# One causal attention layer and six attention nodes on eight cores: row sums totalled on VectorE, score scale folded into queries and keys, causal layer and prologue reordered

**Trace summary.** How to read it: one execution, slowest core, us unless ns; L and a number is a source line. 1 busy time by engine, 2 the same in 40 slices (tenths; PEclk the granted TensorE clock), 3 DMA queues, 4 the chain that set the end, 5 groups by cost and what they waited for, 6 DMA issues and landing times.

```text
span 4930.4 us, 69258 instructions; the slowest of 8 cores (4900.7 to 4930.4 us)
## 1 busy us (share of the span) xinstructions
PE 4388.0 (89%) x20019; PEld 1854.3 (38%) x20019; DVE 2157.9 (44%) x4417; ACT 2598.4 (53%) x2678; POOL 159.5 (3%) x178
## 2 busy tenths in 40 slices
PE   3777779999999999999999998999999999999993
PEld 2322223433434334344334443344443343444431
DVE  2255555044541444523445424445334454245547
ACT  1256564366751667701667414677216675147773
POOL 1000000000000000000000000000000000000003
PEclk8789999999999999999999999999999999999997
DMA  6100013400215102136002153020240022300014
GB/s 120 39 1 1 1 18 66 62 14 14 39 37 86 26 14 44 22 86 87 14 16 38 47 95 57 13 46 5 69 70 13 16 37 56 86 5 5 5 31 145
DMA packets 190871, 202.74 MB, mean 41 GB/s; under 512 B 131910, under 2 KB 132086, under 8 KB 189944
## 3 DMA queue, kind: packets, MB, share of 16 engines
q0 software_dynamic: 45520, 91.24, 12.1%
q1 hardware_dynamic: 145000, 107.08, 8.1%
HBM read 234.98 MB, written 54.53 MB: 59 GB/s over the span
## 4 chain that ended last, share of the span: by engine, by line
PE 72%; DVE 11%; issue 7%; ACT 6%; DMA 2%; DVEq 1%; SPq 0%; ACTq 0%; POOL 0%; POOLq 0%
PE pt L511 12%; PE pt L587 10%; PE pt L487 10%; PE pt L627 9%; PE pt L438 8%; PE pt L430 7%; PE pt L639 5%; ACT att L844 5%; PE pt L693 3%; DVE kh L1084 3%; DVE stat L1095 2%; PE pt L518 2%; DVE prs L1114 2%; PE pt L614 2%; PE pt L684 1%
## 5 line engine op out<-in xcount | busy, mean ns | idle before, releaser
L844 ACT ACTIVATE att<-pt,negM,scal 128x1024 bf16<-128x1024 f32 x1536 | 1766.7, 1200 | 464.5 <-PE pt L587 363.4
L1114 DVE TENSOR_TENSOR prs<-att 128x512 bf16<-128x512 bf16 x1536 | 649.4, 423 | 1335.5 <-PE pt L639 721.2
L587 PE MATMUL pt<-qh,kh 128*128 128x512 bf16 x3072 | 915.2, 380 | 109.5 <-ACT att L844 106.9
L627 PE MATMUL pt<-att,slots 128*128 128x512 bf16 x3072 | 916.2, 380 | 8.6 <-issue 6.9
L639 PE MATMUL pt<-prs,ones_sq 128*128 128x512 bf16 x1536 | 581.5, 380 | 6.3 <-ACT lnt L813 1.2
L587 PEld LDWEIGHTS pt<-qh,kh 128*128 128x128 bf16 x3072 | 271.0, 97 | 507.8 <-issue 305.9
L627 PEld LDWEIGHTS pt<-att,slots 128*128 128x128 bf16 x3072 | 299.0, 98 | 377.1 <-issue 21.2
L430 PE MATMUL pt<-slots,wx 128*128 128x512 bf16 x1792 | 434.9, 387 | 0.0
L844 ACT ACTIVATE att<-pt,negM 128x1024 bf16<-128x1024 f32 (+1 forms) x320 | 296.4, 989 | 136.1 <-PE pt L581 87.8
L487 PE MATMUL pt<-wu,slots 128*128 128x512 bf16 x1280 | 323.1, 415 | 45.3 <-ACT slots L866 34.1
L438 PE MATMUL pt<-slots,ksl 128*128 128x512 bf16 x1536 | 359.5, 379 | 0.0
(11 more groups left out here) (164 smaller groups left out, 3495.1 us busy)
## 6 DMA issues: line engine op xcount, KB each, us to landing
slots<-n_sp SPq DMA_DIRECT2D x40, 512.0 KB, 13.2
wv<-fWe POOLq DMA_DIRECT2D x24, 512.0 KB, 18.3
wx<-fWq POOLq DMA_DIRECT2D x24, 512.0 KB, 11.4
wu<-fWv POOLq DMA_DIRECT2D x24, 512.0 KB, 14.9
wu<-fWo POOLq DMA_DIRECT2D x24, 512.0 KB, 10.9
n_sp<-slots SPq DMA_DIRECT2D x24, 512.0 KB, 2.6
wek_sp<-fWe POOLq DMA_DIRECT2D x5, 2048.0 KB, 30.8
wv<-fWk POOLq DMA_DIRECT2D x20, 512.0 KB, 10.8
```

The costliest lines, as they stand in the source:

```text
L587: m = t.matmul(out[:, r * 512:(r + 1) * 512], kh[:, hb * T + kc * 128:hb * T + (kc + 1) * 128], qh[:, qb * QW:(qb + 1) * QW], start=True, ...
L627: m = t.matmul(pO[ui % 2], sl(Aof[tag], kc * 1024 + h * 128, 128), a[:, r * 512:(r + 1) * 512], start=(kc == 0), stop=(kc == 15))
L844: exd.tell(s.activation(a, src, AF.Exp, bias=negM[:, ui % 2:ui % 2 + 1], scale=sc), (u, p))
L1114: prd.tell(v.tensor_tensor(prs[:, (i % 3) * QW:(i % 3 + 1) * QW], a[:, 0:QW], a[:, QW:2 * QW], ALU.add), it)
```

**Starting point.**

| what | value |
|---|---|
| time, median of 3 | 4938.52 us (4938.36 to 4947.13) |
| the profiled execution's own time | 4931.93 us |
| its span, slowest core | 4930.4 us |
| busy: PE, DVE, ACT | 4388.0, 2157.9, 2598.4 us |
| share of the chain that ended last: PE, DVE, issue, ACT | 72%, 11%, 7%, 6% |
| stretch 200 to 700 us (causal layer): PE, DVE, ACT busy, granted clock | 386.83, 253.53, 285.41 us, 0.91 |
| stretch 2200 to 2800 us (node 2): PE, DVE, ACT busy, granted clock | 554.62, 269.70, 344.77 us, 0.99 |

**Reference program.**

```python
xn = _layernorm(x)
# causal layer: 16 heads of 64
att = softmax(causal_mask(q @ k.T / sqrt(64)))
s = layernorm(att @ v @ Wo + bo) * gamma + beta
# six nodes: 8 heads of 128, no mask
for c in range(6):
    q = ew[c, 0] * (nodes[in_q] @ We[eq] + be[eq])     # k and v the same way, with ew[c, 1], ew[c, 2]
    scores = (q @ Wq[c]) @ (k @ Wk[c]).T / sqrt(128)   # per head
    o = softmax(scores) @ (v @ Wv[c]) @ Wo[c]
    nodes[c] = act_w[c] * o + q
out = x + s * silu(layernorm(nodes[5]))
```

**Change tried.**

- In the nodes, VectorE adds pairs of exponential tiles at full width (1024), adds the pairs up, folds the halves once per unit, and one product with ones spreads the total. `att` has four buffers, not three.
- In the causal layer the values lose their block of ones and are 64 columns per product; sums of four tiles, and each diagonal tile by itself, go through products with 64 columns of ones into `pL`; the four copies out of PSUM go.
- Query, key and F groups are cut into portions over the iterations. F starts at a node's unit 3 and its eviction goes from ScalarE to VectorE. In the causal layer, eight query and key groups are spread evenly over each head's 40 iterations.
- The score scale is taken up as its root in queries and keys.
- The prologue loads parameters on ScalarE's queue, keeps 12 x buffers and runs the normalization further ahead; 8 of the `pq` tiles come before `y`.

```diff
 # values, nodes: iteration order on TensorE
-            scores(0)
-            for i in range(n + 3):
-                if i + 1 < n:
+            for i in range(-1, n + 3):
+                if 0 <= i - 2 < n:
+                    values(i - 2)
+                if 0 <= i + 1 < n:
                     scores(i + 1)
-                if 0 <= i - 1 < n:
-                    values(i - 1)
-                if not last and 0 <= i - 3 < n:
-                    row_sums(i - 3)
-                if i < n:
+                if i >= 8 and i % 8 == 2:
+                    row_sum(units[i // 8 - 1])
+                if 0 <= i < n:
                     beside(i)
...
+    def groups(u):
...
+        for kind, p in ((first, 0), (second, 3)):
+            if (kind == "q" and after_unit(u)) or (kind == "k" and makes_k(u)):
+                out[kind] = [(p, 0, 3), (p + 1, 3, 6), (p + 2, 6, 8)]
+        if fused(u) is not None:
+            out["F"] = [(6, 0, 4), (7, 4, 8)]
...
 # VectorE, nodes
-                prd.tell(v.tensor_tensor(prs[:, (i % 3) * QW:(i % 3 + 1) * QW], a[:, 0:QW], a[:, QW:2 * QW],
-                                         ALU.add), it)
+                trd.tell(v.tensor_tensor(part if k else whole, tile(i - 1), tile(i), ALU.add), seq[i])
+                if k:
+                    v.wait_ge(trd.sem, trd[seq[i]])
+                    chained(v.tensor_tensor(whole, whole, part, ALU.add))
...
+                prd.tell(v.tensor_tensor(prs[:, (ui % 2) * QW:(ui % 2 + 1) * QW], whole[:, 0:512],
+                                         whole[:, 512:1024], ALU.add), u)
...
+            for u in units:
+                prev = before_unit(u)
+                kinds = [k for k in groups(u) if k != "F"] + [None, None]
+                if prev is not None and fused(prev) is not None:
+                    f_out(prev)
+                if prev is not None:
+                    sum_tiles(prev, 3)
+                    total(prev)
+                sum_tiles(u, 0)
+                evict(u, kinds[0])
+                sum_tiles(u, 1)
+                length(u, kinds[0])
+                if prev is not None:
+                    finish(prev)
+                evict(u, kinds[1])
+                sum_tiles(u, 2)
+                length(u, kinds[1])
...
 # causal layer
-                        m = t.matmul(pO[r][:, off:QW], vaug(p, h * 192 + r * 64, 128), a[:, r * 512 + off:(r + 1) * 512],
+                    m = t.matmul(pO[ui % 2][r * 64:(r + 1) * 64, off:QW],
+                                 sl(0, p * 1024 + h * 128 + r * 64, 64), a[:, r * 512 + off:(r + 1) * 512],
...
+                    m = t.matmul(pL[r * 64:(r + 1) * 64, off:QW], ones_sq[:, 0:64],
+                                 a[:, r * 512 + off:(r + 1) * 512], start=(p == 0), stop=(p == 4 * u[2] + 3))
...
-            v.tensor_copy(lnt[0:64, :], pO[0][64:128, :])
-            v.tensor_copy(lnt[64:128, :], pO[1][0:64, :])
-            v.tensor_copy(octx[0:64], pO[0][0:64, :])
-            ocp.tell(v.tensor_copy(octx[64:128], pO[1][64:128, :]), u)
...
+    HEAD_GROUPS = [("k", 0), ("q", 2), ("k", 1), ("q", 3), ("k", 2), ("k", 3), ("q", 4), ("q", 5)]
...
 # prologue
-    xs = [slf(3, i * 1024, 1024) for i in range(4)]
-    xb = [sl(3, 8192 + i * 1024, 1024) for i in range(2)]
+    xs = [slf(1, i * 1024, 1024) for i in range(8)] + [slf(3, i * 1024, 1024) for i in range(4)]
+    NX = len(xs)
+    xb = [sl(3, 8192 + i * 1024, 1024) for i in range(4)]
...
-                    rstd("x", slice(k, k + 1), ("x", k))
+                    for tc in ((0, 1, 2) if k == 0 else (k + 2,)):
+                        if tc < TC:
+                            rstd("x", slice(tc, tc + 1), ("x", tc))
```

More of the change, by code:

```diff
@@ L197, in node_head @@
         return out
-    dense["l"] = [("y", i) for i in range(16)] + node_head(0)
+    dense["l"] = ([("pq", i) for i in range(8)] + [("y", i) for i in range(16)] +
+                  [("pq", i) for i in range(8, 16)] + node_head(0))
     for c in range(5):
@@ L286, in build_nc @@
             avm.mark(it)
[L287 to L290, removed]
+            if is_diag(*it):
                 mkd.mark(it)
+            elif it[1] % 2:
+                trd.mark(it)
         u0 = units[0]
         ngd.mark(u0)
-        qsq.mark(("up", tag))
+        if tag == "l":
+            ngd.mark(units[1])
+        for i in range(2 if tag == "l" else 1):
+            qsq.mark(("up", tag, i))
         for i in range(2):
             ksq.mark(("up", tag, i))
+        if tag == "l":
+            for what, at in l_groups():
+                for t in ((qmm, qev, qsq, qnm, qnx, ngd) if what[0] == "q" else (kmm, kev, ksq, knm, knx)):
+                    t.mark(("l", what[1], what[2]))
+        for u in units if tag == "l" else ():
+            for g in range(u[2]):
+                prd.mark((u, g))
+                lmm.mark((u, g))
         for u in units:
@@ L322, in build_nc @@
         gbd.mark(k)
-    xld = [tally(f"x_load{b}", 16) for b in range(4)]
+    xld = [tally(f"x_load{b}", 16) for b in range(NX)]
     for tc in range(TC):
-        xld[tc % 4].mark(("in", tc))
+        xld[tc % NX].mark(tc)
     xz = [tally(f"x_again{b}", 16) for b in range(4)]
@@ L379, in build_nc @@
     isd.mark(0)
+    rts = tally("score_roots")
+    rts.mark("root")
+    rts.mark("inverse")
     def wait_tile(eng, key):
@@ L423, in q_source, with qbuf, quad, root @@
         return XN if tag == "l" else Bof[tag]
+    def qbuf(u):
+        i = secs[u[0]][0].index(u) % (3 if u[0] == "l" else 2)
+        return qh[:, i * QW:(i + 1) * QW]
+    def quad(j):
+        return tre[:, (j % 2) * 1024:(j % 2 + 1) * 1024]
+    def root(c):
+        return scal[:, 30 + c:31 + c]
+    def q_scale(c):
+        return scal[:, 42 + c:43 + c]
     def tensor_program(t):
-        def q_group(tag, h, qt, out):
-            for kc in range(KC):
+        def q_group(tag, h, qt, out, c0=0, c1=8):
+            for kc in range(c0, c1):
                 m = t.matmul(out, wt("x", kc, h * 128, 128), fch(q_source(tag), kc, qt * QW, QW),
@@ L432, in q_group, with k_group @@
             return m
-        def k_group(tag, h, qt, out):
-            for kc in range(KC):
+        def k_group(tag, h, qt, out, c0=0, c1=8):
+            for kc in range(c0, c1):
                 lhs = wt("v", kc, h * 128, 128) if tag == "l" else \
@@ L471, in dense_section @@
                         src = Bof[nxt] if nxt < 2 else CTX
+                        if first and nxt == 0:
+                            for j in range(8):
+                                wait_tile(t, (sec, "pq", j))
                         if first and nxt >= 2:
@@ L481, in dense_section @@
                         if first:
-                            t.wait_ge(idv.sem, idv["rows"])
+                            t.wait_ge(idv.sem, idv["rows0"])
+                    if first and kind == "y":
+                        t.wait_ge(idv.sem, idv["rows"])
                     if first and kind in ("y", "Z"):
@@ L556, in attention @@
             n = len(seq)
-            last = "l" == tag
+            users = [(kind, u) for u in units for kind in groups(u)]
+            for u in units:
+                if makes_bias(u):
+                    users.insert(users.index(("k", u)) + 1 if u[2] < 3 else users.index(("q", u)) + 1, ("b", u))
             def scores(i):
@@ L572, in scores @@
                         t.wait_ge(qev.sem, qev[prev])
-                        if u[2] == 0:
+                        if qt == 0:
                             t.wait_ge(kev.sem, kev[prev])
[L575 to L588, removed]
+                hb, out = h % 2, pt[i % 2]
+                for r in range(2):
+                    kc = 2 * p + r
+                    m = t.matmul(out[:, r * 512:(r + 1) * 512], kh[:, hb * T + kc * 128:hb * T + (kc + 1) * 128],
+                                 qbuf(u), start=True, stop=True)
                 scm.tell(m, seq[i])
@@ L593, in values @@
                 _, h, qt = u
[L594 to L598, removed]
+                ui = units.index(u)
+                t.wait_ge(exd.sem, exd[seq[i]])
                 if i == 0:
                     wait_tile(t, last_in(sec, 2))
[L601 to L613, removed]
-                        m = t.matmul(pO[r][:, off:QW], vaug(p, h * 192 + r * 64, 128), a[:, r * 512 + off:(r + 1) * 512],
[L615 to L628, removed]
@@ L629, in values @@
-                avm.tell(m, seq[i])
[L631 to L634, removed]
+                    for j in range(16):
+                        wait_tile(t, (sec, "V", j))
+                if p == 0 and ui >= 2:
+                    t.wait_ge(ctx.sem, ctx[units[ui - 2]])
+                a = att[:, (i % 4) * 1024:(i % 4 + 1) * 1024]
+                for r in range(2):
+                    kc = 2 * p + r
+                    m = t.matmul(pO[ui % 2], sl(Aof[tag], kc * 1024 + h * 128, 128), a[:, r * 512:(r + 1) * 512],
+                                 start=(kc == 0), stop=(kc == 15))
@@ new lines, in values, with row_sum @@
```

(210 more changed lines are left out.)

524 lines of the change are left out of this document (258 added, 266 removed).

**After the run.** New time over old: 0.9041, so faster.

The changed kernel takes 4464.29 us (median of 9 runs); the ratio to the kernel before is 0.9041 with a 95% interval of 0.903 to 0.9053, or 474 us less. The forecast was 4400 us with a range of 4290 to 4530. The profiled execution took 4464.07 us, with a span of 4462.5 us, 467.9 less than before.

A forecast was written before the change was run, and what follows sets the result against it. TensorE was taken to set the pace in the six node attention stages, VectorE close behind. Products, stalls, causal layer and prologue summed as 4938 - 290 - 70 - 90 - 90 = 4400 us, rounded; range 4290 to 4530.

The forecast's parts named there:

- The products, 290 us: Node attention: removing 1344 of 1536 row-sum products at 0.216 us each saves 290 us, all of it on the path.
- The stalls, 70 us: Node attention: cutting groups into portions returns around half of the stalls in 80 F (weight-product) units, little elsewhere: 70 us.
- About 10 us of work per unit: Node units: VectorE, with seven double-width adds at 0.6 us each and one total, has about 10 us; TensorE stays the bound.
- The forecast's way to a slower kernel: Nodes: VectorE's in-order queue holds the exponentials, every unit spaced at 16 us, about 5030 us in all; chance of slower 0.03.
- The causal layer, 90 us: Causal layer: four PSUM copies per unit go, groups get evenly spread, about 55 us of row-sum products come in: 90 us gained.
- The prologue, 90 us: Prologue: normalizing further ahead and parallel parameter loads end it 90 us earlier, weight loads then binding.

**Why the prediction was right, and where its terms were off.**

**Main cause.** The kernel is faster by 474 us, and the largest part, 283 us, is that TensorE, which paces the node attention stages, makes 1344 fewer row-sum products: with seven products per unit put back into the changed kernel, it took 283 us longer (309 in one of three runs), with 1.51 us more in every common unit. The prologue ends 116 us earlier and the causal layer is 57 us shorter. The products needed the changes around them. Taken out of the old kernel alone, they gave only 159 us; with the eviction of the fused-weight group moved from ScalarE to VectorE as well, another 102 us came. ScalarE took its instructions in order and stood 2.93 us for that group, with an exponential behind it that TensorE needed. About half of the second step is the rest of the products' price (0.66 us per unit with such a group), the other half an old stall (0.62 us).

**The products, 290 us.** The forecast took 1344 products at 0.216 us, all on the path. It read 0.216 us from a dense section behind node 3; in the attention of the changed kernel eight such products take 1.73 us, the same. There they cost 283 us. The price holds for the whole change and not for the one step.

**The stalls, 70 us: this is the step that failed.** The forecast said that cutting the groups into portions would return about half of TensorE's waits in the nodes. Between the units of the nodes 260.7 us were saved, while the products alone make 186 x 1.51 = 281: the waits did not fall by 70 us, they grew by 20. In units with a fused-weight group they fell from 1.91 to 1.51 us, in plain ones they rose from 0.86 to 1.13, and in the last unit of a head from 0.96 to 2.01. Portions are not at fault: with the groups made whole again the kernel took 4512 us, 48 more. What took the place of the old waits are two turns through VectorE's in-order queue.

- The keys' last products are followed by one iteration (0.86 us) before the product of their squares, which needs an eviction of 0.75 us and a square of 0.42; TensorE waited 0.68 us there. With that product one iteration later the kernel took 4395 us, 70 less. With whole groups the same wait was 1.21 us, as the eviction stood behind the query lengths in VectorE's order.
- In the last unit of a head, VectorE makes two full-width adds before it reads the query length, and the next head's first exponential waits for the bound that comes of it. This is read from the trace; no run tests it.

**What the forecast left out.** Between the nodes, at their ends, and in the section ahead of node 0, another 34.5 us came. About 9 us of it are the row-sum products of the nodes' first units. 11.5 us are waits of the first fused-weight group for a weight load in the kernel before (6.4 us in node 2, 4.9 in node 3, 0.2 in node 4). They are gone, probably because that group now comes three units later; no run tests that alone.

**VectorE's amount of work does not bind, its order does in places.** About 10 us of work per unit was forecast and the trace has about 10.1 (12.15 us less its 2.1 us of idle time). The dependent adds start 0.79 us apart, not 0.6. The amount is not what holds a plain unit at 12.15 us: with the key length product one iteration later and the same VectorE work it took 11.65 us. The forecast's way to a slower kernel, VectorE's queue spacing all units at 16 us, did not come about (its sum, 4938 + 290 - 190, gives 5038 us and not 5030); the two waits above are its mechanism in small.

**The causal layer, 90 us: it gave 56.7.** The forecast counted four copies out of PSUM of 0.69 us per unit, which is 88 us of VectorE's time over 32 units; but TensorE had waited only 33.6 us for them. The row-sum products came in at 65.2 us of TensorE's busy time, close to the 55 forecast. The forecast left out that the value products became narrower, 64 columns of stationary data instead of 128, and went from 183.0 to 125.7 us. TensorE's busy time in the layer fell by only 11 us, so most of the gain came from waits. These rows compare the layer before and after (window, length, busy time and instructions of each engine, granted clock, DMA share, GB/s):

```profile
241.00:773.00 532.00, 407.91 (x1800) 124.98 (x1798) 282.27 (x740) 332.32 (x382) 5.74 (x8) 0.92 0.06 9
```

```profile
125.00:606.00 481.00, 397.29 (x2150) 119.05 (x2150) 283.48 (x758) 336.58 (x382) 5.75 (x8) 0.93 0.09 13
```

Time without a product fell from 124 to 84 us. What TensorE waited for in the layer (us in total, times, longest us), before:

```profile
PE pt L684 <- DVE sqb L1088: 61.7, 28, 2.7
PE pt L614 <- DVE ksl L1060: 33.6, 24, 2.4
PE pt L614 <- DVE att L1126: 17.8, 36, 1.8
```

and after:

```profile
PE pt L666 <- DVE att L1305: 33.7, 34, 2.2
PE pt L497 <- DVE stat L1256: 15.0, 13, 1.9
PE pt L489 <- DVE stat L1262: 8.1, 21, 0.5
```

The waits for the key squares fell from 61.7 to 3.2 us and those for the copies out of PSUM (33.6) went, as forecast. The wait for the diagonal mask grew from 17.8 to 33.7 us, perhaps because the mask now stands behind wider adds in VectorE's order, and waits for the length maxima, some 30 us, are new. No run tests these apart.

**The prologue, 90 us: it gave 116.0.** The prologue normalizes and transposes the tiles of x and makes the values. The forecast put a tile at the low clock, with 6.8 us of products, and expected weight loads to bind. In the trace the chain of waits stands on a weight load until 34.7 us, and the first value product starts 43 us earlier than before; from 50 us on TensorE runs without a gap at full clock, 4.55 us a tile instead of 10.24. With the normalization factor made in the tile's own turn again, the kernel took 50 us more and the granted clock fell to 0.69 (100 to 150 us): once the waits were gone the clock came back too, and the forecast had kept it low. The earlier parameter loads and the deeper x buffers were tested by no run. By the Trainium skill, "TensorE: Matmul & The Clock Gate", section on HAM oscillation, waits between bursts of products bring the clock down again; the trace agrees, with a granted clock of 0.67 from 100 to 200 us in the kernel before, where TensorE waited in every tile, and 1.00 from 50 to 100 us after, where it did not.

The errors partly cancelled: 26 us too little for the prologue and about 25 for what was left out, against 33 too much for the causal layer and 90 for the stalls. That the total came out within 64 us is in part luck.

**What to carry to other kernels.**

Removing work from the engine that paces a loop pays its full price only if the others can deliver earlier as well: here 1344 products of 0.216 us gave 159 us of 290 when taken out alone, and cost 283 in the new order. Look in each in-order queue for an instruction that waits for a long group while feeders of the pacing engine stand behind it, and move it to another queue. When a group's result has to pass another engine, check that between its last product and the first use of the result there is more work than that turn takes, and what stands ahead of the eviction in the other engine's order; here one line that moved such a use by an iteration was worth 70 us.

**What the hardware showed that was not expected.**

- The exponential of 128 x 1024 elements took 1200 ns with its scale read from memory (`pt,negM,scal`) and 1111 ns with a constant scale (`pt,negM`), over 256 instructions in node 2 of each kernel. Over 1536 of them that is 137 us of ScalarE's time; no run shows what it is worth in the kernel's time. The causal layer of the kernel before, with a constant scale, already showed 1115 ns.
- Two value products of 512 columns that use 64 columns of stationary data each, and write to different halves of the partitions, start at the same time. In the causal layer of the changed kernel, what follows such a pair starts mostly 0.34 us behind it (109 of 191 pairs; 0.21 to 0.27 us in 34), where a pair with 128 columns takes 0.43 us in the nodes. By the Trainium skill, "TensorE: Matmul & The Clock Gate", section on packing small matmuls, products in different tiles of the array run at the same time; the trace agrees that they do, but mostly in part, 0.34 us being more than the 0.216 of one product.
